# Keys and values of all contexts computed in one strand, PSUM handed out in pairs of banks, and a new order

## The diff under test

A new strand, "keys", runs once. It loads all 16 contexts (1232 rows), turns them, projects the first cross attention's keys for four contexts and its values for two contexts at a time, norms all rows, and projects the second cross attention's keys (four contexts in one product of 308 columns) and values (one product for each context) for each pair of heads. ScalarE puts the results into staging tiles, and they are stored to DRAM. Each batch loads them back: `kl` and `vl` in cross, and in the perceiver `cl` for each pair of heads, into one of three slots. The perceiver's `qkv` then works on the 256 latent columns alone; its scores are written by two products, one over 256 columns and one over the 77 of the slot. The context's steps leave both strands, and only two of the four cross weights are reloaded for each batch. The new strand's tiles use the room of perceiver and causal tiles, whose first writers wait for it. The planner gives two-bank users an even first bank where one is free in time, and one-bank users a bank whose partner is taken; the period and the handicaps have other values.

```diff
@@ -155,8 +156,9 @@
                 if 0 <= b - back < by_name[of].batches:
                     start = max(start, ready.get((of, b - back, name), 1e9))
             if start < 1e9 and s.psum:
-                when, first = min((max(bank_free[f:f + s.psum[0]]), f) for f in range(n_banks + 1 - s.psum[0]))
-                start = max(start, when)
+                spans = [(max(bank_free[f:f + s.psum[0]]), f) for f in range(n_banks + 1 - s.psum[0])]
+                start = max(start, min(spans)[0])
+                first = min((f % 2 == 1 if s.psum[0] == 2 else bank_free[f ^ 1] <= start, when, f) for when, f in spans if when <= start)[2]
             if start < 1e9:
                 can[e, strand] = start, b, s, first
         e = min(can, key=lambda queue: can[queue][0])[0]
...
+    add(0, "bound", DVE, 0.6, [Far("cross", "mload", 1)], ["bound0"])
     add(0, "x1T", PE, 0.6, ["ln1c"], psum=(1, "x1Tx"))
-    add(0.6, "cT", PE, 0.3, [Far("cross", "ctxload", 1)], psum=(1, "cTx"))
     add(0.9, "x1Tx", SCALAR, 0.6, ["x1T"])
     add(1, "bo", POOL, 1.4, ["x1T"])
-    add(1.2, "cTx", SCALAR, 0.31, ["cT"])
-    add(17.5, "ctxload", SYNC, 0.2, ["cT", ("scx", 1, 1)])
+    add(-12, "kl", SYNC, 0.1, [Far("keys", ("cks", 3), 0), Far("cross", "kb", 1)])
+    add(-11, "vl", SYNC, 0.1, [Far("keys", ("cvs", 7), 0), Far("cross", ("av0", 3), 1)])
+    add(17.5, "mload", SYNC, 0.1, [("scx", 1, 1)])
     add(2.2, "cq", PE, 1.75, ["x1Tx", Far("cross", "lc", 1)], psum=(1, "cqx"))
-    add(2.4, "ck", PE, 0.6, ["cTx"], psum=(1, "ckx"))
-    add(2.6, "cv", PE, 0.9, ["cTx"], psum=(1, "cvx"))
     add(4.2, "cqx", SCALAR, 0.97, ["cq"])
-    add(4.8, "ckx", SCALAR, 0.6, ["ck", "cv"])
-    add(5.6, "cvx", DVE, 0.57, ["cv"])
-    add(6.4, "kb", DVE, 0.81, ["ckx"])
+    add(-4, "kb", DVE, 0.81, ["kl", Far("cross", "wo0", 1)])
     for i in range(4):
         t, c = i // 2, i % 2
         add(8.2 + 1.6 * i, ("sc", t, c), PE, 0.6, ["cqx", "kb"], psum=(2, ("scx", t, c)))
...
     add(t + 0.5, "wo", PE, 6.9, [("o", NE - 1), "lwo"], psum=(1, "y0"))
@@ -357,26 +356,24 @@
 
     S = Steps()
     add = S.add
-    add(0, "mask", DVE, 0.2, [Far("perceiver", "ctxload", 1), Far("perceiver", ("s", NE * NT - 1), 1)])
-    S.norm(0.2, "lx", [Far("causal", "ln4c", 0)])
+    add(0, "mask", DVE, 0.26, [Far("perceiver", "mload", 1), Far("perceiver", ("s", NE * NT - 1), 1)])
+    add(1, "mload", SYNC, 0.1, ["mask"])
+    S.norm(0.2, "lx", [Far("causal", "ln4c", 0)], [Far("keys", ("xk", NE - 1, 3), 0)])
     add(5, "latT", PE, 0.6, ["lxc"], psum=(1, "lat"))
     add(5.8, "lat", SCALAR, 1.13, ["latT"])
-    S.norm(6.2, "cx", [Far("perceiver", "ctxload", 1)], ["latT"])
-    add(8.7, "ctxload", SYNC, 0.2, ["cxc"])
-    add(10.3, "ctxT", PE, 0.3, ["cxc"], psum=(1, "ctx"))
-    add(10.9, "ctx", SCALAR, 0.83, ["ctxT"])
 
     def project(t, p):
         after = [("av", p - 2)] if p > 1 else []
-        add(t - 12, ("wl", p), SYNC, 0.3, [("qkv", p - 2) if p > 1 else Far("perceiver", ("qkv", NE - 2 + p), 1)])
-        add(t, ("qkv", p), PE, 3.3, ["lat", "ctx", ("wl", p)], psum=(2, ("qkvx", p)))
-        add(t + 0.5, ("qkvx", p), SCALAR, 1.16, [("qkv", p)] + after)
+        add(t - 12, ("wl", p), SYNC, 0.3, [("qkv", p - 2) if p > 1 else Far("perceiver", ("qkv", NE - 2 + p), 1), Far("keys", ("xk", NE - 2 + p % 2, 3), 0)])
+        add(t - 8, ("cl", p), SYNC, 0.1, [("av", p - 3) if p > 2 else Far("perceiver", ("av", NE - 3 + p), 1), Far("keys", ("xks", NE - 1, 3), 0)])
+        add(t, ("qkv", p), PE, 2.6, ["lat", ("wl", p)], psum=(2, ("qkvx", p)))
+        add(t + 0.5, ("qkvx", p), SCALAR, 0.82, [("qkv", p)] + after)
 
     project(12, 0)
     II = 5.0
     for v in range(NE * NT):
         t, p = 18 + II * v, v // NT
-        add(t, ("s", v), PE, 0.75, [("qkvx", p), "mask"], psum=(2, ("ex", v)))
+        add(t, ("s", v), PE, 0.85, [("qkvx", p), "mask", ("cl", p)], psum=(2, ("ex", v)))
         add(t + 1.0, ("mx", v), DVE, 0.84, [("s", v)])
         add(t + 2.0, ("ex", v), SCALAR, 1.5, [("mx", v)] + ([("turn", v - 2)] if v > 1 else []), [("ex", v, 0)])
         add(t + 3.3, ("rc", v), DVE, 0.17, [("ex", v)])
...
@@ -418,6 +415,40 @@
         add(t, ("xload", b), SYNC, 0.1, [Far("perceiver", "spill", -b), ("xT", b - 3) if b > 2 else ("weight", 2)])
         add(t + 6, ("xT", b), PE, 0.6, [("xload", b)], psum=(1, ("xc", b)))
         add(t + 7, ("xc", b), SCALAR, 0.6, [("xT", b)])
+    return S.sorted()
+
+
+def key_steps(NE):
+
+    S = Steps()
+    add = S.add
+    for i in range(5):
+        add(i, ("rT", i), PE, 0.6, [Far("front", "xp", 0)], psum=(1, ("rTx", i)))
+        add(i + 1, ("rTx", i), SCALAR, 0.6, [("rT", i)])
+        S.norm(6 + 5 * i, ("n", i), [("nc", i - 1) if i else Far("front", "low", 0)], [("rT", i)])
+    for g in range(4):
+        for c in range(2):
+            t = 8 + 3 * g + c
+            add(t, ("ck", g, c), PE, 1.05, [("rTx", 4)], psum=(1, ("ckx", g, c)))
+            add(t + 1, ("ckx", g, c), SCALAR, 0.5, [("ck", g, c)] + ([("cks", g - 2)] if g > 1 else []))
+        add(t + 2, ("cks", g), SYNC, 0.1, [("ckx", g, 1)])
+    for h in range(8):
+        t = 20 + 2 * h
+        add(t, ("cv", h), PE, 1.75, [("rTx", 4)], psum=(1, ("cvx", h)))
+        add(t + 1, ("cvx", h), SCALAR, 1.0, [("cv", h)] + ([("cvs", h - 2)] if h > 1 else []), [("cvx", h, 0)])
+        add(t + 2, ("cvs", h), SYNC, 0.1, [("cvx", h)])
+    for i in range(5):
+        add(38 + i, ("nT", i), PE, 0.6, [("nc", i)], psum=(1, ("nTx", i)))
+        add(39 + i, ("nTx", i), SCALAR, 1.15, [("nT", i), ("cv", 7), ("ck", 3, 1)])
+    add(43, "zero", POOL, 2.0, [("nT", 4)])
+    for p in range(NE):
+        t = 46 + 12 * p
+        add(t - 16, ("wl", p), SYNC, 0.2, [("xk", p - 2, 3)] if p > 1 else [])
+        for g in range(4):
+            n = 4 * p + g
+            add(t + 3 * g, ("xk", p, g), PE, 2.8, [("nTx", 4), ("wl", p)], psum=(2, ("xkx", p, g)))
+            add(t + 3 * g + 3, ("xkx", p, g), SCALAR, 1.15, [("xk", p, g), "zero"] + ([("xks", (n - 3) // 4, (n - 3) % 4)] if n > 2 else []))
+            add(t + 3 * g + 4, ("xks", p, g), SYNC, 0.1, [("xkx", p, g)])
     return S.sorted()
 
...
@@ -492,14 +523,15 @@
     return steps
 
 Lean = namedtuple("Lean", "begin handicap")
-EVEN, PERIOD = 0.0035, 193
+EVEN, PERIOD = 0.0031, 199
 LEANS = {
-    "perceiver": Lean(426, {PE: 0.01, DVE: 0.32, SCALAR: 0.41, POOL: -0.45}),
-    "causal": Lean(236, {PE: 0.03, DVE: 0.1, SCALAR: 0.47, POOL: 1.65}),
-    "cross": Lean(146, {PE: -0.15, DVE: 0.12, SCALAR: -0.1, POOL: 1.22}),
-    "scan": Lean(30, {PE: -0.0, DVE: 0.75, SCALAR: 0.68, POOL: 4.32}),
-    "front": Lean(-49, {PE: -0.17, DVE: -0.31, SCALAR: 30.86, POOL: 6.9}),
-    "ahead": Lean(3377, {PE: 33.13, DVE: 50.9, SCALAR: 15.24, POOL: 15.29}),
+    "perceiver": Lean(383, {PE: 0.01, DVE: -0.35, SCALAR: 0.58, POOL: -0.84}),
+    "causal": Lean(229, {PE: -0.08, DVE: -0.27, SCALAR: 0.34, POOL: 4.03}),
+    "cross": Lean(167, {PE: -0.39, DVE: -0.36, SCALAR: 0.59, POOL: 4.3}),
+    "scan": Lean(37, {PE: -0.17, DVE: 0.44, SCALAR: 0.88, POOL: 3.18}),
+    "front": Lean(-13, {PE: -0.55, DVE: -0.12, SCALAR: 9.45, POOL: 26.14}),
+    "keys": Lean(81, {PE: 1.11, DVE: 0.71, SCALAR: 7.76, POOL: 14.41}),
+    "ahead": Lean(3561, {PE: 9.04, DVE: 62.84, SCALAR: 20.12, POOL: 42.01}),
 }
 
 
...
+        a_aT, a_attn, a_probs, a_probsT, a_stat, a_norm = attention_tiles("a", PW)
+        SLOT = S2 + P
+        x_room = sb(ph1, "x_room", [P, 2 * 3 * T + 3 * SLOT + ND * T])
+        x_v0, x_k0 = T, 2 * T
+        x_pairs = [x_room[:, i * 3 * T:(i + 1) * 3 * T] for i in range(2)]
+        x_slots = [x_room[:, 6 * T + i * SLOT:6 * T + (i + 1) * SLOT] for i in range(3)]
+        x_latT = x_room[:, 6 * T + 3 * SLOT:].rearrange("p (c t) -> p c t", c=ND)
+        x_rows, o5 = (x_pairs[i][:, 0:NT * D].rearrange("p (t d) -> p t d", t=NT) for i in range(2))
+        x_aT, x_attn, x_probs, x_probsT, x_stat, x_norm = attention_tiles("x", NK * T)
+        contextT = x_room[:, 0:ND * B * S2].rearrange("p (c n) -> p c n", c=ND)
+        free_attn = x_attn[:, F0 * ND:]
...
-                e.dma_start(c_context[0:S2, :], I["ctx"][b + 1]).then_inc(*ctx_a_load.inc())
+            elif s == "kl":
+                g.wait_all(cross_k_stored)
+                if b:
+                    g.wait_ge(*C.done(b - 1, "kb"))
+                e.dma_start(kT0, cross_k_dram[b]).then_inc(*cross_k_load.inc())
+            elif s == "vl":
+                g.wait_all(cross_v_stored)
+                if b:
+                    g.wait_ge(*C.done(b - 1, ("av0", 3)))
+                e.dma_start(vpad[:].rearrange("k h d -> k (h d)"), cross_v_dram[b]).then_inc(*cross_v_load.inc())
...
+
+            n = b * NE + p
+            return x_slots[n % 3], slot_load[n % 3].at(n // 3 + 1)
+
...
             elif k == "qkv":
                 p, bank, w = s[1], wide_bank_of(X, b, s), x_weight[s[1] % 2]
                 g.wait_ge(*x_weight_load[p % 2].at(3 * ((b * NE + p) // 2 + 1)))
-                g.wait_ge(*X.done(b, "ctx"))
```

(105 more changed lines are left out.)

236 lines of the change are left out of this document (139 added, 97 removed).

## The computation

```python
x = layernorm(x + mamba(x))                        # state space scan: 512 channels, 16 states
x = layernorm(x + cross0(x, ctx, ctx, mask_q))     # 16 heads of 16; keys and values from ctx
x = layernorm(x + ternary_ffn(x))                  # 256 -> 1024 -> 256
x = layernorm(x + causal_attention(x))             # 16 heads of 64, with a norm of its own inside
x = layernorm(x + cross1(ctx, x, mask_k))          # 16 heads of 64
x = layernorm(x + quantised_ffn(x))                # scales are maxima over all of x

# cross1(features=ctx, latents=x):
x_ = layer_norm(features); lat = layer_norm(latents)
q = lat @ Wq
kv_in = concatenate([x_, lat])                     # 77 + 256 keys
k, v = kv_in @ Wk, kv_in @ Wv
out = softmax(q k^T * scale + mask) @ v @ Wo
```

## Baseline

| | |
|---|---|
| time, median of 3 runs | 3782.62 us (3781.0 to 3789.3) |
| profiled execution | 3778.74 us, its span 3776.9 us |
| mean granted TensorE clock | 0.941 |
| TensorE busy | 3242.3 us (86%), 19044 matmuls |
| VectorE, ScalarE, GpSimd busy | 2586.3 us (68%), 2241.7 us (59%), 1840.2 us (49%) |
| HBM read, written | 209.90 MB, 12.58 MB |

### Its profile

The page is one execution under the profiler, slowest core; times in us unless marked ns, Lnnn a source line. Parts: engine busy times, 40 slices in busy tenths (PEclk is TensorE's granted clock), DMA queues, the critical chain, the costliest instruction groups (busy, mean ns, idle before and its releaser), DMA issues.

```text
span 3776.9 us, 51863 instructions
## 1 busy us (share of the span) xinstructions
PE 3242.3 (86%) x19044; PEld 2376.1 (63%) x19044; DVE 2586.3 (68%) x3719; ACT 2241.7 (59%) x5102; POOL 1840.2 (49%) x1937
## 2 busy tenths in 40 slices
PE   3167899999999999999999999999998989769879
PEld 2145667676767676767676767676776666544337
DVE  4777767686868777768686868686866642214985
ACT  4245666666666666666666666666665645324652
POOL 1556564646464646464646565656564622110321
PEclk8578999999999999999999999999999999879989
DMA  4011212121222222222222212222222221210002
GB/s 124 3 55 52 64 50 78 54 77 55 74 58 74 58 74 58 74 58 71 61 70 62 71 57 70 62 67 65 67 64 65 71 70 51 89 34 0 1 0 81
DMA packets 304301, 225.87 MB, mean 60 GB/s; under 512 B 25856, under 2 KB 298144, under 8 KB 299440
## 3 DMA queue, kind: packets, MB, share of 16 engines
q1 hardware_dynamic: 304048, 222.55, 19.3%
HBM read 209.90 MB, written 12.58 MB: 59 GB/s over the span
## 4 chain that ended last, share of the span: by engine, by line
PE 64%; DVE 12%; POOL 10%; ACT 6%; issue 3%; DMA 3%; SPq 1%; POOLq 0%; DVEq 0%; ACTq 0%
PE banks L964 11%; PE banks L1079 6%; PE banks L1437 4%; PE banks L1447 4%; PE banks L1414 4%; PE banks L1426 4%; PE banks L1410 3%; POOL x_attn L1561 3%; PE banks L1408 3%; PE banks L1678 3%; PE banks L1082 3%; PE banks L1095 2%; PE banks L1117 2%; DMA cross_w<-w_ternary 2%; PE banks L780 2%
## 5 line engine op out<-in xcount | busy, mean ns | idle before, releaser
L1561 POOL TENSOR_SCALAR x_attn<-x_attn,x_stat 128x333 f32<-128x333 f32 x512 | 380.0, 755 | 542.3 <-DVE x_stat L1488 542.2
L920 DVE TENSOR_TENSOR_SCAN states<-decay,states 128x1024 f32<-128x1024 f32 x256 | 591.5, 2332 | 0.0
L934 ACT ACTIVATE decay<-dtT,a_neg 128x255 f32<-128x255 f32 x1024 | 439.6, 499 | 114.8 <-DVE states L920 114.2
L949 POOL TENSOR_TENSOR y_sum<-y_sum,states 128x512 f32<-128x512 f32 x256 | 328.6, 1283 | 129.8 <-DVE states L924 129.6
L914 DVE TENSOR_TENSOR states<-uT,banks 128x1024 f32<-128x1024 f32 x256 | 309.1, 1212 | 113.5 <-POOL y_sum L951 104.3
L1542 ACT ACTIVATE x_attn<-banks 128x768 f32<-128x768 f32 x256 | 207.2, 809 | 239.7 <-PE banks L1437 238.8
L951 POOL TENSOR_TENSOR y_sum<-y_sum,states 128x512 f32<-128x512 f32 x256 | 328.5, 1283 | 20.1
L1484 DVE TENSOR_REDUCE x_stat<-banks 128x2 f32<-128x666 f32 x256 | 215.7, 843 | 175.2 <-PE banks L1429 173.8
L1354 POOL TENSOR_SCALAR a_attn<-a_attn,a_stat 128x128 f32<-128x128 f32 (+1 forms) x512 | 258.5, 523 | 146.3 <-DVE a_stat L1217 146.3
L924 DVE TENSOR_TENSOR states<-states,banks 128x1024 f32<-128x1024 f32 x256 | 304.6, 1202 | 0.0
L1437 PE MATMUL banks<-ident,x_attn 128*128 128x128 f32 x1536 | 222.1, 282 | 89.1 <-POOL x_attn L1561 60.4
(11 more groups left out here) (247 smaller groups left out, 7406.4 us busy)
## 6 DMA issues: line engine op xcount, KB each, us to landing
cross_w<-w_ternary SPq DMA_DIRECT2D x32, 1024.0 KB, 4.9
a_weight<-a_wq_scaled SPq DMA_DIRECT2D x128, 128.0 KB, 2.5
a_weight<-a_wk SPq DMA_DIRECT2D x128, 128.0 KB, 2.5
a_weight<-a_wv SPq DMA_DIRECT2D x128, 128.0 KB, 2.4
x_weight<-p_wq_scaled SPq DMA_DIRECT2D x128, 128.0 KB, 2.5
x_weight<-p_wk SPq DMA_DIRECT2D x128, 128.0 KB, 2.5
x_weight<-p_wv SPq DMA_DIRECT2D x128, 128.0 KB, 2.3
wo<-a_wo SPq DMA_DIRECT2D x16, 1024.0 KB, 5.7
```

The costliest lines, as they stand in the source:

```text
L920: e.tensor_tensor_scan(f, d, f, 0.0, ALU.mult, ALU.add).then_inc(*S.inc(b, s))
L934: m = e.activation(decay[c // 2][:, c % 2, q, 1:T], dtT[b % 2][:, c, 1:T], ACT.Exp, scale=a_neg[:, c, 2 * n + q:2 * n + q + 1])
L949: e.tensor_tensor(part_of, part_of, state[i][:, :, 0, :], ALU.add).then_inc(*S.inc(b, ("acc", n, i, 0)))
L1561: m = e.tensor_scalar(pr, pr, stat[:, 2, j:j + 1], 1.0, ALU.mult, ALU.mult)
```

## Timing with the edit

The edit saved 1.7% of the run time.

The kernel with the change takes 3719.34 us (median of 4 runs, 3715.63 to 3722.68) against 3781.81 us before: 62.5 us less, ratio 0.9833 with a 95% interval of 0.9819 to 0.9847.

A forecast was written before the change was run, and what follows sets the result against it. TensorE was taken to bound the long middle, busy 460.4 of 500 us. From 3782.6 us, less 105 net TensorE work, plus 20 for the delayed start, less 10 for banks and order: about 3688 us, range 3640 to 3750.

The forecast's parts named there:

- TensorE's work sets the period of the batches: Long middle of the kernel: TensorE bounds it, busy 460.4 of 500 us against VectorE 379 and ScalarE 332.
- 105 us of TensorE's work less: Sixteen batches: work that leaves, some 145 to 155 us, against 43 us for split scores; about 6.6 us a batch.
- 20 us more for a later start: First batches: the strand's norms and evictions share VectorE and ScalarE with the scan; attention waits for keys stored and reloaded.
- 10 us less for the bank rule and the new order: Whole kernel: 10 us given back for pairs of banks and the new order.
- The moved work falls where TensorE idled: Between 95 and 190 us: TensorE busy only 17.4 of 95 us, the first batch still in its scan.
- What the split of the scores costs: Perceiver scores: 333-column products at 208 ns become 256 columns at 150 and 77 nearer 100; adds 43 us, at most 75.
- its terms for what leaves: Batches: values 76.8 us, key columns 21 to 33, first cross attention's keys 16.8, its values and context transposes 27.
- the 33 taken for the narrower keys: Second cross attention: dropping 77 extra key columns saves at least about 21 us, more likely 33.
- a microsecond of a TensorE group was counted as a microsecond of time: Batches: the net of about 105 us was taken as nearly all on TensorE's path and subtracted from the time.
- the rival account: Batches, rival in the experiments: gain came from bank rule and new order, TensorE has slack; no chance given.

## Afterwards

### Why the prediction was right

The forecast was 3688 us, range 3640 to 3750, faster. The kernel took 3719.3 us, 62.5 less than before where 94 was forecast. The direction and the mechanism held: work moved out of the batches into a stretch where TensorE idled, and TensorE's work sets the period of the batches. Most of the sizes were off, and some of the errors cancelled. The forecast was a sum: 105 us of TensorE's work less, 20 us more for a later start, 10 us less for the bank rule and the new order. In the same form the profile has 75.4 us less of TensorE's work, 8.3 us more at the start and, for the order, 6.3 us more of TensorE's idle time.

**Main cause: TensorE's work left the batches, and TensorE's work sets their period.** From the end of the first batch to the end of the last, TensorE was busy for 75.4 us less (2439.3 against 2514.8) and idle for 6.3 us more, so that the stretch took 69.1 us less: 180.3 us a batch instead of 184.9. TensorE is as busy in the middle as before (459 of 500 us). With as many products of the shape of the context's values put back into every batch of the changed kernel, order and banks untouched, 55.3 of the 62.5 us were gone (3774.7 us). With the context's value products left out of the kernel before, at its own order and banks, it gained 48.9 us (3732.6). These two runs put back or took out one part of the moved work, the largest; the whole of it was never tested at an unchanged order. The steps that left VectorE do not explain the gain: between the same two ends its busy time rose by 38 us.

**The moved work falls where TensorE idled.** This step held. TensorE had been busy for 17.4 us between 95 and 190 us and is now for 77.3; all of the strand, 143.6 us by its rows, is done by 439 us, and the first batch ends only 8.3 us later; 20 us had been set aside for that. The granted clock of the stretch rose from 0.54 to 0.85. The clock has two levels, 1.2 and 2.4 GHz, and a mean of 0.54 is nearly all at the lower. The Trainium skill ("TensorE: Matmul & The Clock Gate", "What's actually happening") says the clock is throttled by default and activity releases it; the two rows agree. Other work got cheaper there as well: up to the first batch's end the granted clock is 0.93 instead of 0.83, and the 160 TensorE instructions that form the state space input in that time took 38.9 us instead of 44.0.

**What the split of the scores costs.** Forecast 43 us, at most 75, from 150 ns for 256 columns and about 100 for 77. Measured (184.1 + 90.6) - 213.3 = 61.4 us: 180 ns for the 256 columns, not the 150 of the causal attention's products of that shape, and 88 ns for the 77. In the kernel's code the causal attention's 256-column products follow its 128-column ones, while here they come first in their step; whether that makes the 30 ns was not tested. The Trainium skill (same page, "Why this matters for your kernels") says that products of few rows run at the same time when they lie in different row groups. Full-height products of 256 columns take 258.8/1024 = 253 ns here, so the halves do overlap here, though not fully.

**The net on TensorE.** Forecast about 105 us; its terms for what leaves add up to 142 to 154 us, not to 145 to 155, which changes little. By the groups' rows: 76.8 for the values, 309.4 - 258.8 = 50.6 for queries and keys, 16.8 + 16.5 + 5.6 + 5.1 = 44.0 for the first cross attention and the transposes, less 61.4, which is 110.0 us. That the net held is luck in part: the split cost 18 us more than forecast, and queries and keys gave 18 more than the 33 taken for the narrower keys. At the 253 ns of the row after, the keys gave 165.1 - 129.4 = 35.7 us; the other 14.9 came from the queries, whose shape did not change and whose row had held 282 ns.

**The step that failed: a microsecond of a TensorE group was counted as a microsecond of time.** At a fixed order it bought 0.72 us where values were added (55.3 for 77.3) and 0.64 where they were taken away (48.9 for 76.8). At those rates 110.0 us are worth 70 to 79 us, and the batches gave 69.1. Less the 8.3 us at the start, that is the 60.8 us by which the span before its last batch's store shrank. A large part of the rate is in the rows themselves: products of neighbouring groups overlap, so that all TensorE rows of the kernel before add up to 3604 us where the engine was busy for 3242. The rows of the two runs changed by 77.3 and 76.8 us, TensorE's total only by 65.0 and 55.5. In the change itself about 11 of the 110 us lay ahead of the first batch's end; for the other 99 by the rows, TensorE's busy time between the two ends fell by 75.4.

**The order.** 10 us had been given back for the bank rule and the new order. The changed kernel's order shows no gain: TensorE's idle time between 700 and 3000 us is 196 us where it had been 185. Orders that did gain show it there. The kernel before with another order and nothing else took 3729.5 us, 52.8 less, and had 136 us of idle time; with the bank rule and an order of its own, but every computation left in its batch, it took 3740.4 us, 41.1 less, and had 108. So the rival account, that the measured gain came from the new order, does not fit the changed kernel, though an order can be worth as much. With another order the changed kernel took 3613.8 us, 105.5 less, had 134 us of idle time and a granted clock of 1.00 instead of 0.97 in that stretch. This is outside the forecast's range: that the measured time fell inside it depended on which order the change was measured with. Some waits shrank and others grew. Waits of TensorE in that stretch, before (line and what it waited for, us, times, longest):

```profile
PE banks L964 <- DMA cross_w<-w_ternary: 29.3, 12, 5.0
...
PE banks L1447 <- ACT x_attn L1542: 26.3, 35, 0.9
...
PE banks L1437 <- ACT a_attn L1310: 22.4, 13, 1.9
...
PE banks L1117 <- ACT a_attn L1317: 10.3, 13, 0.9
```

and after:

```profile
PE banks L1015 <- DMA cross_w<-w_ternary: 44.4, 12, 6.5
...
PE banks L1474 <- ACT a_attn L1329: 39.1, 25, 2.3
...
PE banks L1149 <- ACT a_attn L1336: 23.3, 41, 0.9
...
PE banks L1484 <- ACT x_attn L1564: 9.9, 11, 0.9
```

The feed-forward's weights are waited for 15.1 us more. The perceiver's turning (L1437 before, L1474 after) waits 16.7 us more for ScalarE's exponentials of the causal attention; by its code it needs nothing of them but the PSUM banks that they read. The causal attention waits 13.0 us more for its turned probabilities, the perceiver 16.4 us less for its own.

**The bank rule** is not needed for the gain. The strand with the old rule and an order of its own took 3671.7 us, 47.7 less than the changed kernel. Whether pairs of banks help stays open: without the strand 3729.5 us with the old rule and 3740.4 with pairs, with the strand 3671.7 and 3613.8, each with one order, and another order by itself moved a kernel by 52.8 and by 105.5 us.

### What to carry to other kernels

Work that every batch repeats on the full engine can be moved whole into the start of a pipeline, where that engine waits for the first batch: here 143.6 us of it cost 8.3 us of time. Price what a batch loses at less than its rows say, here 0.64 to 0.72, by adding or leaving out one group at an unchanged order, which also shows whether the engine binds. To tell a gain by less work from a gain by a better order, look whether the engine's busy time or its idle time fell between the first and the last batch's end. Judge a change to a kernel with a planned order by more than one order, since the order alone moved these kernels by 52.8 and 105.5 us.

### What the hardware showed that I had not expected

VectorE's scans took 636.2 us instead of 591.5, with the same 256 instructions, before and after:

```profile
L920 DVE TENSOR_TENSOR_SCAN states<-decay,states 128x1024 f32<-128x1024 f32 x256 | 591.5, 2332 | 0.0
...
L971 DVE TENSOR_TENSOR_SCAN states<-decay,states 128x1024 f32<-128x1024 f32 x256 | 636.2, 2504 | 2.4 <-ACT decay L985 2.1 <-issue 0.2
```

Four lines of the timeline of the changed kernel (start, length, engine, operation):

```profile
1509.40 2.25 POOL L1358 TENSOR_TENSOR c_attn<-c_attn,l_stat 128x1232 f32<-128x1232 f32 x1
...
1511.71 6.42 DVE L971 TENSOR_TENSOR_SCAN states<-decay,states 128x1024 f32<-128x1024 f32 x2
...
1511.88 4.11 POOL L1358 TENSOR_TENSOR c_attn<-c_attn,l_stat 128x1232 f32<-128x1232 f32 x1 [0.23 <-DVE l_stat L1215]
...
1541.00 4.46 DVE L971 TENSOR_TENSOR_SCAN states<-decay,states 128x1024 f32<-128x1024 f32 x2
```

A pair of scans with no GpSimd work beside it takes 4.46 us, and GpSimd's product of that shape 2.25 us, most of it beside a reduction. Started together they took 6.42 and 4.11 us, nearly the sum of both, 6.71. The Trainium skill ("SBUF — State Buffer", "SBUF: two separate sides") says that a VectorE instruction with two inputs in SBUF and a GpSimd instruction that reads SBUF share a pair of ports, and whichever starts first holds it while the other waits; these lines agree. The mean scan was between 2332 and 2504 ns in the eight kernels measured, and 2332, 2372, 2486 ns in three that differ in order and bank rule alone. That such meetings make up the whole of this spread was not tested.
